# Placing a mixture-of-experts stage in single steps, and its gates in four pieces, inside the TensorE order of a four-stage transformer kernel

## What was changed

The unit is taken apart. `w1` is the W1 product of one chunk, `w2` the W2 product of one chunk, `y` the handling of an expert's output; each is placed by itself. `route` is cut into four calls with the same 32 steps. The list is written out anew: chunks come in other numbers and orders between the steps of A and B. One more slot for the hidden activations (`HT_SLOTS` 4) lets W1 run up to four chunks ahead of W2; room for it comes from laying `hqt` over `qt`, and VectorE's `ffn` gets two waits that guard an area shared with the group before. Part C holds two `w2` and one `y` where it held three units and one output.

```diff
-HT_SLOTS = 3
+HT_SLOTS = 4
-TAIL = 3
-FILL = (6, 3, 2, 4, 2, 2, 1, 4, 1, 1, 1, 0, 0)
+CHUNKS_W1 = EXPERTS * FC
+ROUTE_PARTS = ((0, 8), (8, 14), (14, 26), (26, 32))
...
-    s = a("norm", 0) + setup("m_split") + tail(last, TAIL) + a("turn", 0)
-    s += b("out", 0) + a("q0") + [("C", "last_y", ())] + a("ctx_split") + b("out", 1) + setup("qkv_split") + a("s0") + a("v0")
-    s += v1(0, 1, 2) + b("norm3") + a("pt0") + v1(3) + a("k1", 0) + setup("quant_w") + a("pv0") + v1(4, 5)
-    s += b("turn3") + v1(6, 7) + a("k1", 1) + a("k1", 2) + a("k1", 3) + b("logits")
-    s += a("norm", 1) + a("quant1") + b("route") + experts(FILL[0])
-    s += setup("ffn_weights", "consts") + a("turn", 1) + experts(FILL[1])
-    s += a("gate_up", 0) + a("ffn", 0) + experts(FILL[2]) + a("gate_up", 1) + experts(FILL[3])
-    s += a("ffn", 1) + a("hqt", 0) + a("hqt", 1) + experts(FILL[4]) + a("down", 0) + a("down", 1) + experts(FILL[5])
-    s += a("hqt", 2) + a("hqt", 3) + experts(FILL[6]) + a("down", 2) + a("down", 3) + setup("w1_split")
-    s += a("norm", 2) + experts(FILL[7]) + a("turn", 2) + experts(FILL[8])
-    s += a("q1", 0) + a("q1", 1) + a("s1", 0) + a("soft_in", 0) + a("exp1", 0) + a("q1", 2) + experts(FILL[9])
-    s += a("s1", 1) + a("soft_in", 1) + a("soft_out", 0) + experts(FILL[10]) + a("exp1", 1)
-    for hp in range(PAIRS):
...
-            s += experts(1)
-        s += a("o1", hp)
...
+    s = w2(1, C) + a("norm", 0) + w2(1, C) + setup("m_split") + a("turn", 0) + y(C) + b("out", 0) + a("q0")
+    s += a("ctx_split") + b("out", 1) + setup("qkv_split") + a("s0") + a("v0") + a("v1", 0, 0) + a("v1", 0, 1)
+    s += a("v1", 1, 0) + b("norm3") + a("pt0") + a("v1", 1, 1) + a("k1", 0) + setup("quant_w") + a("pv0")
+    s += a("v1", 2, 0) + a("v1", 2, 1) + b("turn3") + a("v1", 3, 0) + a("v1", 3, 1) + a("k1", 1) + a("k1", 2)
+    s += a("k1", 3) + b("logits") + a("norm", 1) + w1(1) + a("quant1") + b("route", 0) + w1(3) + w2(2) + w1(1)
+    s += b("route", 1) + w1(1) + w2(1) + b("route", 2) + w2(1) + b("route", 3) + w1(1) + y()
+    s += setup("ffn_weights") + w1(1) + w2(1) + setup("consts") + w2(1) + w1(1) + a("turn", 1) + w2(2) + y()
+    s += w1(2) + w2(1) + a("gate_up", 0) + a("ffn", 0) + a("gate_up", 1) + w1(2) + w2(2) + w1(2) + w2(1) + y()
+    s += a("ffn", 1) + w2(1) + w1(2) + a("hqt", 0) + w2(1) + a("hqt", 1) + w2(1) + w1(2) + w2(1) + y()
+    s += a("down", 0) + w2(1) + a("down", 1) + a("hqt", 2) + a("hqt", 3) + w1(1) + a("down", 2) + a("down", 3)
+    s += w1(1) + w2(2) + setup("w1_split") + a("norm", 2) + w1(2) + w2(2) + a("turn", 2) + y() + w1(1) + w2(1)
+    s += a("q1", 0) + w2(1) + a("q1", 1) + a("s1", 0) + a("soft_in", 0) + a("exp1", 0) + a("q1", 2) + a("s1", 1)
+    s += a("soft_in", 1) + a("soft_out", 0) + w1(2) + w2(1) + a("exp1", 1) + a("s1", 2) + w2(1) + a("pt1", 0)
+    s += a("soft_in", 2) + w1(1) + a("soft_out", 1) + y() + a("q1", 3) + a("o1", 0) + a("exp1", 2) + w1(1)
+    s += a("s1", 3) + a("pt1", 1) + a("soft_in", 3) + a("soft_out", 2) + a("q1", 4) + w1(1) + a("k1", 4)
...
+    s += a("q1", 6) + a("k1", 6) + a("o1", 3) + a("exp1", 5) + a("s1", 6) + a("pt1", 4) + a("soft_in", 6)
+    s += a("soft_out", 5) + a("q1", 7) + a("k1", 7) + a("o1", 4) + w2(1) + a("exp1", 6) + a("s1", 7)
+    s += a("pt1", 5) + w2(1) + a("soft_in", 7) + a("soft_out", 6) + w2(1) + a("o1", 5) + a("exp1", 7) + w2(1)
+    s += y() + a("pt1", 6) + w1(1) + a("soft_out", 7) + w1(1) + a("o1", 6) + a("pt1", 7) + w1(1) + w2(1)
+    s += a("o1", 7) + setup("area_free")
...
-        hqt = sb("hqt", [P, 2, CHUNKS, P])
+        hqt = flat(qt[:, :, :])[:, 0:2 * IPAD].rearrange("p (s c n) -> p s c n", s=2, c=CHUNKS)
...
             def ffn(g, pair):
+                if pair == 0 and g > 0:
+                    dve.wait_ge(logit_kept.semaphore, logit_kept.at(g - 1, 1))
+                    dve.wait_ge(x4_done.semaphore, x4_done.at(g - 1, 1))
...
-            def expert(g, n):
-                if n < EXPERTS * FC:
...
+            def w1_(g, n):
+                if n == 0:
+                    pe.wait_ge(w1_lo_done.semaphore, 1)
+                if n == 1:
+                    pe.wait_ge(logit_kept.semaphore, logit_kept.at(g, 1))
+                if n >= 2:
+                    pe.wait_ge(h_kept.semaphore, h_kept.at(g, n - 1))
+                split_products(hbank[:, n % 2, :], both(w1_hi, w1_lo, slice(n * P, (n + 1) * P)),
+                               both(x4_hi, x4_lo, slice(None))).then_inc(h_filled[n % 2].semaphore, 1)
+
+            def w2_(g, n):
+                e, f = divmod(n, FC)
+                if f == 0:
+                    pe.wait_ge(y_kept.semaphore, y_kept.at(g, e - 1))
+                pe.wait_ge(h_kept.semaphore, h_kept.at(g, n + 1))
+                for t in range(TILES):
+                    mm = pe.matmul(ybank[:, e % 2, tok(t)], ht[:, n % HT_SLOTS, tok(t)], w2s[:, n, :],
+                                   start=(f == 0 and t == 0), stop=(f == FC - 1 and t == TILES - 1),
+                                   skip_group_check=True)
+                if f == FC - 1:
+                    mm.then_inc(y_filled.semaphore, 1)
```

More of the change, by code:

```diff
@@ L39 @@
 ROUTE_STEPS = 32
-TAIL = 3
 Y_SLOTS = 4
-FILL = (6, 3, 2, 4, 2, 2, 1, 4, 1, 1, 1, 0, 0)
+CHUNKS_W1 = EXPERTS * FC
+ROUTE_PARTS = ((0, 8), (8, 14), (14, 26), (26, 32))
 def schedule():
-    unit = iter(range(EXPERTS * FC + 1))
+    late = {"w1": 0, "w2": 2, "y": 1}
+    first = {n: iter(range(total)) for n, total in (("w1", CHUNKS_W1), ("w2", CHUNKS_W1), ("y", EXPERTS))}
+    last = {n: iter(range(total - late[n], total)) for n, total in (("w1", CHUNKS_W1), ("w2", CHUNKS_W1),
+                                                                 ("y", EXPERTS))}
+    C = "C"
     def a(name, *args):
@@ L57, in b, with of_experts, w1 @@
         return [("B", name, args)]
[L59 to L66, removed]
+    def of_experts(name, n, part):
+        return [(part, name, (next(last[name] if part == C else first[name]),)) for _ in range(n)]
+    def w1(n, part="B"):
+        return of_experts("w1", n, part)
@@ L68, in setup, with w2, y @@
+    def w2(n, part="B"):
+        return of_experts("w2", n, part)
+    def y(part="B"):
+        return of_experts("y", 1, part)
     def setup(*names):
         return [("S", name, ()) for name in names]
-    last = EXPERTS * FC + 1 - TAIL
-    s = a("norm", 0) + setup("m_split") + tail(last, TAIL) + a("turn", 0)
-    s += b("out", 0) + a("q0") + [("C", "last_y", ())] + a("ctx_split") + b("out", 1) + setup("qkv_split") + a("s0") + a("v0")
-    s += v1(0, 1, 2) + b("norm3") + a("pt0") + v1(3) + a("k1", 0) + setup("quant_w") + a("pv0") + v1(4, 5)
@@ L81, in schedule @@
-    s += a("norm", 2) + experts(FILL[7]) + a("turn", 2) + experts(FILL[8])
-    s += a("q1", 0) + a("q1", 1) + a("s1", 0) + a("soft_in", 0) + a("exp1", 0) + a("q1", 2) + experts(FILL[9])
-    s += a("s1", 1) + a("soft_in", 1) + a("soft_out", 0) + experts(FILL[10]) + a("exp1", 1)
-    for hp in range(PAIRS):
[L85 to L93, removed]
-            s += experts(1)
-        s += a("o1", hp)
-        if hp + 2 < PAIRS:
-            s += a("exp1", hp + 2)
@@ L98, in schedule @@
-    s += [("B", "expert", (i,)) for i in unit if i < last] + setup("area_free")
-    assert sum(step[1] == "expert" for step in s) == EXPERTS * FC + 1
+    s = w2(1, C) + a("norm", 0) + w2(1, C) + setup("m_split") + a("turn", 0) + y(C) + b("out", 0) + a("q0")
+    s += a("ctx_split") + b("out", 1) + setup("qkv_split") + a("s0") + a("v0") + a("v1", 0, 0) + a("v1", 0, 1)
+    s += a("v1", 1, 0) + b("norm3") + a("pt0") + a("v1", 1, 1) + a("k1", 0) + setup("quant_w") + a("pv0")
+    s += a("v1", 2, 0) + a("v1", 2, 1) + b("turn3") + a("v1", 3, 0) + a("v1", 3, 1) + a("k1", 1) + a("k1", 2)
@@ new lines, in schedule @@
+    s += a("s1", 3) + a("pt1", 1) + a("soft_in", 3) + a("soft_out", 2) + a("q1", 4) + w1(1) + a("k1", 4)
+    s += a("o1", 1) + a("exp1", 3) + a("s1", 4) + a("pt1", 2) + a("soft_in", 4) + a("soft_out", 3) + a("q1", 5)
+    s += a("k1", 5) + a("o1", 2) + a("exp1", 4) + a("s1", 5) + a("pt1", 3) + a("soft_in", 5) + a("soft_out", 4)
+    s += a("q1", 6) + a("k1", 6) + a("o1", 3) + a("exp1", 5) + a("s1", 6) + a("pt1", 4) + a("soft_in", 6)
+    s += a("soft_out", 5) + a("q1", 7) + a("k1", 7) + a("o1", 4) + w2(1) + a("exp1", 6) + a("s1", 7)
@@ L100, in schedule @@
+    s += a("pt1", 5) + w2(1) + a("soft_in", 7) + a("soft_out", 6) + w2(1) + a("o1", 5) + a("exp1", 7) + w2(1)
+    s += y() + a("pt1", 6) + w1(1) + a("soft_out", 7) + w1(1) + a("o1", 6) + a("pt1", 7) + w1(1) + w2(1)
+    s += a("o1", 7) + setup("area_free")
+    assert all(next(rest, None) == total - late[n] for n, rest, total in (
+        ("w1", first["w1"], CHUNKS_W1), ("w2", first["w2"], CHUNKS_W1), ("y", first["y"], EXPERTS)) if late[n])
     return s
@@ L467, in _ @@
             run({"qkv_split": qkv_split, "consts": consts_wait, "w1_split": w1_split, "down": down, "ctx_split": ctx_split,
```

(110 more changed lines are left out.)

## The computation

```python
def reference(x, ctx_1024, mask0, mask1, Wq0, Wk0, Wv0, w_gate, w_up, w_down, Wq1, Wkv1, Wout, b_out, Wr, br, W1, b1, W2, b2):
    x = x + attention_1_head(layernorm(x), ctx_1024, mask0, Wq0, Wk0, Wv0)          # head of 128
    h = silu(fp4_linear(layernorm(x), w_gate)) * fp4_linear(layernorm(x), w_up)      # 352 wide, blocks of 16
    x = x + fp4_linear(h, w_down)
    x = x + attention_16_heads(layernorm(x), ctx_1024, mask1, Wq1, Wkv1, Wout) + b_out   # heads of 64
    # 8 experts on the un-normalised x; the gates are entmax-1.5 of the router's logits
    gates = entmax(x @ Wr + br, alpha=1.5)                                           # [T, 8]
    gates = where(gates > 1e-9, gates, 0)
    y = relu(einsum('td,edf->etf', x, W1) + b1) @ W2 + b2                            # per expert 128 -> 512 -> 128
    return x + einsum('etd,te->td', y, gates)
```

## Baseline

| | before |
|---|---|
| time, median of 3 | 1990.82 us (1990.78 to 1991.31) |
| profiled execution: time, span | 1988.87 us, 1987.1 us |
| PE busy | 1834.8 us (92%) |
| DVE busy | 1419.9 us (71%) |
| ACT busy | 1027.5 us (52%) |
| POOL busy | 377.2 us (19%) |
| PE busy in each of the stretches 200 to 318, 318 to 436, 436 to 554 us | 112.44, 112.44, 112.43 of 118 us |
| PE busy from 0 to 100 us | 49.8 us |
| waits of PE from 250 to 1850 us for evacuated p1t (L1054) and for the first softmax (L957) | 8.2 us in 13 waits, 10.7 us in 14 waits |

### Its profile

One profiled execution on the slowest core, in us unless ns is written; L12 is line 12 of the kernel. 1 busy time (PEld: TensorE's weight loads), 2 busy tenths in 40 slices (PEclk: granted clock), 3 DMA queues, 4 the chain that ended last, 5 costly groups with the idle time before them and its releaser, 6 DMA issues. The chain is left out here.

```text
span 1987.1 us, 40598 instructions
## 1 busy us (share of the span) xinstructions
PE 1834.8 (92%) x16315; PEld 1607.1 (81%) x16315; DVE 1419.9 (71%) x4046; ACT 1027.5 (52%) x1832; POOL 377.2 (19%) x326
## 2 busy tenths in 40 slices
PE   5489999999999999999999999999999999999988
PEld 4378888888888888888888888888888888878878
DVE  6777777767877777777777777777777777777651
ACT  3264645545564464645546464564645546464543
POOL 2202121131112212121131211212021131211213
PEclk8699999999999999999999999999999999999989
DMA  4000000000000000000000000000000000000000
GB/s 159 25 13 4 2 21 2 21 1 7 15 2 21 1 21 1 2 21 1 21 1 7 16 2 21 1 21 1 2 21 2 21 1 7 16 2 6 1 7 6
DMA packets 33322, 25.97 MB, mean 13 GB/s; under 512 B 10416, under 2 KB 30192, under 8 KB 32880
## 3 DMA queue, kind: packets, MB, share of 16 engines
q1 hardware_dynamic: 33136, 23.38, 3.8%
HBM read 19.18 MB, written 4.19 MB: 12 GB/s over the span
## 5 line engine op out<-in xcount | busy, mean ns | idle before, releaser
L1096 PEld LDWEIGHTS ybank<-w2s,ht 128*128 128x128 f32 x4096 | 534.1, 191 | 54.2 <-issue 8.9
L563 ACT ACTIVATE ht<-hbank,b1s 128x512 f32<-128x512 f32 x512 | 351.7, 687 | 412.9 <-PE hbank L883 408.4
L1096 PE MATMUL ybank<-w2s,ht 128*128 128x128 f32 x4096 | 540.6, 275 | 2.5 <-ACT ht L563 2.5
L449 POOL TENSOR_TENSOR setup_area<-setup_area,gates 128x512 f32<-128x512 f32 x128 | 135.9, 1062 | 1293.3 <-DVE setup_area L858 1293.3
L881 PE MATMUL hbank<-x_hi,w_hi 128*128 128x512 f32 x512 | 241.6, 472 | 0.0
L882 PE MATMUL hbank<-x_lo,w_hi 128*128 128x512 f32 x512 | 203.5, 398 | 0.0
L883 PE MATMUL hbank<-x_hi,w_lo 128*128 128x512 f32 x512 | 202.8, 396 | 0.0
L473 ACT ACTIVATE p1t<-bank 64x512 f32<-64x512 f32 x256 | 151.6, 592 | 78.5 <-PE bank L1042 77.1
L453 POOL TENSOR_TENSOR setup_area<-setup_area 128x512 f32<-128x512 f32 x128 | 163.1, 1274 | 10.0
L776 DVE TENSOR_TENSOR s<-bank,mask_s 128x512 f32<-128x512 f32 x128 | 88.4, 691 | 97.2 <-PE bank L1033 97.2
L1054 PE MATMUL bank<-p1t,v 128*64 128x128 f32 x2048 | 141.4, 280 | 13.4 <-ACT p1t L473 13.4
(11 more groups left out here) (188 smaller groups left out, 3314.6 us busy)
## 6 DMA issues: line engine op xcount, KB each, us to landing
x_in<-in_x SPq DMA_DIRECT2D x16, 256.0 KB, 2.9
ct<-in_ctx_t SPq DMA_DIRECT2D x16, 256.0 KB, 3.2
out<-setup_area SPq DMA_DIRECT2D x16, 256.0 KB, 2.3
mask_s<-in_mask SPq DMA_DIRECT2D x32, 64.0 KB, 2.8
w2s<-in_w SPq DMA_DIRECT2D x1, 2048.0 KB, 10.7
setup_area<-in_w SPq DMA_DIRECT2D x1, 2048.0 KB, 8.6
mask_u<-in_mask SPq DMA_DIRECT2D x16, 64.0 KB, 3.1
v<-in_wkv_t SPq DMA_DIRECT2D x1, 512.0 KB, 4.5
```

What stands on the lines that cost most here:

```text
L449: pool.tensor_tensor(y, y, wide(gates[:, :, e], D), ALU.mult).then_inc(y_weighed.semaphore, 1)
L563: act.activation(ht[:, n % HT_SLOTS, :], hbank[:, n % 2, :], ACT.Relu, bias=b1s[:, n:n + 1])\
L1096: mm = pe.matmul(ybank[:, e % 2, tok(t)], ht[:, (n - 1) % HT_SLOTS, tok(t)], w2s[:, n - 1, :], start=(f == 0 and t == 0), stop=(f == FC - ...
```

## A guess before measuring

TensorE was taken to bound the steady part, with gain only from its idle time. Per group 4.3 us saved less 1.3 given back is 3.0 us, times 14 is 42 us; forecast 1951 us, range 1936 to 1974.

## Measured

The edit saved 3.9% of the run time.

The changed kernel takes 1911.74 us (median of 4, 1910.94 to 1913.9), against 1990.8 us before in the same set: ratio 0.9611, 95% interval 0.9599 to 0.9622.

The account below looks back on a forecast made before the run.

Parts of the forecast that it names:

- Which waits go: TensorE's waits in each group: 5.4 us in sum, of which 0.8 stays and 0.3 is left over, so 4.3 saved.
- The hqt wait's cause: At hqt, a ring bank VectorE frees late because ScalarE's tanh stands behind four ReLUs: 13.4 us over some 14 periods.
- What a wait is worth: TensorE's steady part: no matmul is removed, so gain can only come from idle time, about 5.5 us per group.
- What is given back: Costs of the new order in each group, taken off the 4.3 us saved: 1.3 us.
- Turn 0: About 2.4 us of chunks ahead are gone, the norm ends only 1.85 us before it: new wait of 0.5 us.
- Four W1 in a row and two gate_up steps in a row: Such runs of like steps in a group cost perhaps 0.5 us by waits for evacuations.
- New neighbours of W1 and W2: Two W2 in a row before transposes cost 0.15 us more each than before a W1; about 0.3 us per group net.
- How many groups: The 3.0 us per group counts 14 times, 42 us; set-up and drain stay.
- The gates in four pieces: The four gate pieces change nothing, since nothing of VectorE stands between them.

## Looking back

### Why the forecast had the direction and mechanism right and the size half

The main cause of the measured gain: TensorE waits far less. In a steady group it was idle 5.58 us and is idle 0.79 us, as many matmuls are done, and the period falls from 118.77 to 113.5 us. Whole expert units in new places, with nothing taken apart, already brought 46.7 of the 79 us.

The forecast was 40 us, from a sum of 3.0 us in each of 14 groups (42 us by that sum); 79 us came. What failed is the size of the sum's terms: 1.0 us too much was taken off for new waits and new neighbours, 0.8 us of lost overlap was priced at nothing, 0.5 us too much waiting was left over, and the end of the kernel was to gain nothing where it gained 4.9 us.

**Which waits go: right.** The forecast hid the waits of the feed-forward's first product, gate_up 0, for xt_lo (1.37 us), of the transposes hqt 0 for their bank (0.96 us), of the first softmax transposes in the second attention's loop (1.01 us) and of its first product o1 0 for p1t (0.63 us), and kept the one at the first attention's softmax (0.77 us). All came so. For gate_up 0 the reason is seen in the traces: VectorE's chain up to xt_lo is as long as before, 19.9 us from the norm's first operation, while TensorE's work beside it, without the wait, grew by about 2 us. The forecast left over 0.3 us per group that didn't stay: the later softmax wait (0.67 us) and a small one for a ReLU (0.17 us) went as well. Hidden in all: 4.79 us per group against 4.3 us forecast.

**The hqt wait's cause: right.** The step that frees its bank waited for a tanh that stood behind four ReLUs in ScalarE's order. With that step alone moved two units earlier in the kernel before, the time fell to 1972.1 us, ratio 0.9903 (0.9888 to 0.9918), and the wait was gone.

**What a wait is worth: mis-sized.** The forecast priced each wait at its idle time. Where matmuls follow each other, the next starts before the last is through; a wait loses that too. The W2 ahead of gate_up 0 took 2.42 us start to start with a wait of 1.37 us, and takes 0.81 us without: 0.24 us more than the wait. By the same reckoning it is 0.16 us at hqt 0, 0.16 us at the ReLU, and 0.07 us each at o1 0 and at the two softmax waits: 0.77 us per group. The run with one step moved shows it by itself: a wait of 0.96 us gone, a period 1.27 us shorter. The Trainium skill, in "TensorE: Matmul & The Clock Gate", section "Step-by-step: what each phase is for", says that the drain of one matmul overlaps the fill of the next; the traces agree, as a W2 chunk lasts 1.05 us and the next product starts 0.81 us after it did.

**What is given back: the largest error, 1.3 us forecast and 0.3 us measured.** Hidden waits and lost overlap make 4.79 + 0.77 = 5.56 us, and the period fell by 5.25 us, so 0.3 us went back; it is what remains of the sum, not a measurement by itself. The forecast had three parts.

- Turn 0, the transposes behind the first norm, was to wait 0.5 us, since 2.4 us of chunks ahead of it are gone and the norm had ended only 1.85 us before it. No wait came. The forecast carried over the norm's end from the kernel before and didn't ask what had fixed it. Two things had: the keeping of an expert's output, 0.7 us, stood between the last softmax and the norm and now stands ahead of both; and GpSimd's addition of that output ran beside the norm's small operation on the mean, which took 1.17 us instead of 0.17 us. So the norm ended 1.8 us sooner, counted from the last softmax transposes, and 1.2 us of room were left. With that one step put back in the changed kernel, the operation took 1.17 us again, turn 0 waited 0.28 us, and the time rose from 1911.7 to 1918.8 us.
- Four W1 in a row and two gate_up steps in a row were to cost another 0.5 us. The two gate_up steps cost nothing (3.97 us, against 4.04 us for the two apart). The four W1 take 3.23 us where 0.78 us and three times 0.70 us are the rule, 0.35 us more. The timeline of the changed kernel shows why: the third, at 947.97 us, starts when the first one's ReLU (947.23 us, 0.69 us long) is through.

```profile
947.03 0.40 PE L887 MATMUL hbank<-x_hi,w_hi 128*128 128x512 f32 x1
947.23 1.39 ACT L554 ACTIVATE ht<-hbank,b1s 128x512 f32<-128x512 f32 x2 [0.60 <-PE hbank L889]
947.50 0.40 PE L889 MATMUL hbank<-x_hi,w_lo 128*128 128x512 f32 x1
947.97 0.50 PE L887 MATMUL hbank<-x_hi,w_hi 128*128 128x512 f32 x1
948.78 0.40 PE L887 MATMUL hbank<-x_hi,w_hi 128*128 128x512 f32 x1
```

- New neighbours of W1 and W2 were to cost 0.3 us net. The 0.35 us of the four W1 use up what went back, so the neighbours cost next to nothing: without waits, lost overlap and those 0.35 us, the W1 chunks of a period take 0.8 us less than before and the W2 chunks 0.8 us more. With the runs of like products turned into alternation the kernel took 1916.6 us, 4.9 us more, and 0.26 of its 0.29 us per group lay where a later tanh delayed the transposes' input hid; how like products are grouped is no cause of the gain.

**How many groups: right, but the end was left out.** The forecast counted 14 periods and let set-up and drain stay. Fourteen periods shrank, by 5.2 us each on average; the first one, beside the set-up, grew by 0.5 us; the last group's part A behind the periods gained 4.9 us. The difference adds up: 3.0 us forecast, 0.5 for the waits that were to stay, 1.0 for what was not given back and 0.77 for lost overlap make 5.27 us for a steady period, which fell by 5.25 us. Fourteen periods gave 72.8 us and the end 4.9 us, less 0.5 us: 77.2 us between the spans of the two profiled executions, where the medians differ by 79 us.

**The gates in four pieces: argued, not run.** Only W1 and W2 steps stand between the four, and VectorE has no part in those, so its order is the one that a single piece would give. The fourth slot for hidden activations is needed by the runs of W1; it was not tried by itself. How much of the 32 us beyond whole units needs the single steps stays open as well: the runs show that re-placing takes the first 47 us, not that whole units could not take more.

### What to carry to other kernels

When one engine sets the end and is still idle in each period (5.6 of 118.8 us here), list its waits by place in one period, with what each step's release hangs on in the order of every other engine; moving one step of ScalarE ahead of two expert units was worth 19 us. Price a wait by the distance from start to start with and without it, which was 1.1 to 1.3 times the idle time for the five larger waits that went here. Before a wait is forecast from a margin in the old trace, ask what the old end hung on, and whether the change moves that as well.

### What the runs showed of the hardware

A VectorE tensor_scalar of four columns lasts 0.17 us, but 1.17 us when it starts just behind a GpSimd tensor_tensor: GpSimd's ran from 1036.06 to 1037.34 us, VectorE's from 1036.19 to 1037.36 us. It goes the other way too: GpSimd's addition that started at 1030.92 us, 0.07 us behind a VectorE tensor_tensor of 0.69 us with two inputs in SBUF, lasted 1.76 us instead of 1.28 us. The Trainium skill, in "SBUF — State Buffer", section "Who interferes with whom", has it that VectorE in a two-port mode and GpSimd contend for a port pair which the first one holds for its whole instruction, and that a VectorE instruction with two inputs in SBUF contends with GpSimd's reads. The first pair agrees: both end within 0.02 us of each other. The second agrees in that GpSimd's was the longer one, but it ended 1.14 us behind VectorE's, less than its usual 1.28 us, so it was not held up for all of that time. A small operation on a chain thus costs 1 us by where a large one of another engine happens to stand.
